# Stage seams, constant TensorE products and the order of attention's maxima in a two-layer transformer kernel

**Profile.** How to read it: one execution, slowest core, us unless ns; L and a number is a source line. 1 busy time by engine, 2 the same in 40 slices (tenths; PEclk the granted TensorE clock), 3 DMA queues, 4 the chain that set the end, 5 groups by cost and what they waited for, 6 DMA issues and landing times. The chain is left out here.

```text
span 616.5 us, 12624 instructions
## 1 busy us (share of the span) xinstructions
PE 533.1 (86%) x4504; PEld 387.2 (63%) x4504; DVE 465.6 (76%) x1052; ACT 355.2 (58%) x610; POOL 228.7 (37%) x237
## 2 busy tenths in 40 slices
PE   1599999885999998996899999879998988878992
PEld 1478788663444444475788766558885666566761
DVE  4988877878888888165788789846656699966985
ACT  3647735433777777723877468645535455522883
POOL 2244423467500001001222147643432166662575
PEclk9889999997899999997999999989996699999997
DMA  8600001656500000001000001104555000010133
GB/s 293 233 1 0 1 20 50 160 136 158 168 3 2 1 2 1 7 0 60 1 0 2 1 27 43 51 17 112 146 146 145 1 3 2 2 39 4 56 99 120
DMA packets 41861, 35.64 MB, mean 58 GB/s; under 512 B 3409, under 2 KB 38609, under 8 KB 41809
## 3 DMA queue, kind: packets, MB, share of 16 engines
q1 hardware_dynamic: 40272, 30.75, 17.5%
q0 software_dynamic: 1536, 4.20, 2.4%
HBM read 16.06 MB, written 2.10 MB: 29 GB/s over the span
## 5 line engine op out<-in xcount | busy, mean ns | idle before, releaser
L1368 DVE TENSOR_REDUCE mx<-ps 128x2 f32<-128x512 f32 x128 | 82.0, 684 | 9.8 <-PE ps L552 8.4
L1673 POOL TENSOR_TENSOR rstd<-ve,powers 128x2 f32<-128x2 f32 x32 | 25.8, 808 | 164.2 <-DVE ve L1268 164.1
L991 ACT ACTIVATE work<-ps,small 128x1024 f32<-128x1024 f32 x64 | 71.1, 1115 | 24.9 <-PE ps L692 24.2
L655 PE MATMUL ps<-work,vaug 128*32 128x256 f32 (+1 forms) x1024 | 73.0, 384 | 9.4 <-DVE vouts L1445 7.2
L526 PE MATMUL ps<-late,stacks 128*128 128x256 f16 x512 | 62.1, 276 | 10.1 <-DVE stacks L1313 10.1
L512 PE MATMUL ps<-late 128*128 128x256 f16 x512 | 61.6, 280 | 7.6 <-DVE late L1304 4.7
L891 ACT ACTIVATE stacks<-ps,b1s 128x256 f32<-128x256 f32 x128 | 51.3, 468 | 22.0 <-PE ps L512 19.4
L512 PEld LDWEIGHTS ps<-late 128*128 128x128 f16 x512 | 50.3, 100 | 18.4 <-issue 11.2
L526 PEld LDWEIGHTS ps<-late,stacks 128*128 128x128 f16 x512 | 50.5, 99 | 17.3 <-DVE stacks L1313 8.8
L575 PE MATMUL ps<-turned_x,wqk 128*128 128x256 f32 x256 | 60.6, 382 | 0.7 <-ACT turned_x L873 0.7
L1313 DVE SCALAR_TENSOR_TENSOR stacks<-stacks,small 128x1024 f16<-128x1024 f32 x32 | 49.7, 1553 | 14.7 <-ACT stacks L899 14.5
(11 more groups left out here) (145 smaller groups left out, 1155.5 us busy)
## 6 DMA issues: line engine op xcount, KB each, us to landing
stacks<-ropes SPq DMA_DIRECT2D x128, 128.0 KB, 2.7
table<-in_c_tables SPq DMA_DIRECT2D x4, 512.0 KB, 8.2
out_x<-x SPq DMA_DIRECT2D x7, 256.0 KB, 2.2
x<-in_L_attn_x SPq DMA_DIRECT2D x1, 1536.0 KB, 11.3
wqkv<-in_L_attn_w_qkv SPq DMA_DIRECT2D x2, 768.0 KB, 7.0
stacks<-in_w1T SPq DMA_DIRECT2D x1, 1024.0 KB, 5.0
stacks<-in_w2T SPq DMA_DIRECT2D x1, 1024.0 KB, 7.7
vouts<-in_gatewT SPq DMA_DIRECT2D x1, 626.0 KB, 4.0
```

The lines of the kernel that those rows point to most:

```text
L655: m = nc.tensor.matmul(to[32 * g:32 * g + 32, cols], vaug[:, p, j, h, :], rhs, start=(j == 0), stop=(j == TT - 1), tile_position=(0, 32 * g))
L991: nc.scalar.activation(probs[:, q % 2, j], ps[:, 2 + 2 * j:4 + 2 * j, :].rearrange("p a (b n) -> p (a b) n", b=2), ACT.Exp, scale=sc(S_SCA ...
L1368: V.tensor_reduce(mx[:, p, j, 8 * e + pair:8 * e + pair + 2], bank(base + e, 2, T), AX.X, ALU.max).then_inc(max_done, 1)
```

**Old kernel.**

- time, median of three: 614.87 us
- profiled execution: its own time: 618.25 us
- profiled execution: span in the trace: 616.5 us
- mean granted TensorE clock: 0.954 of full
- busy: TensorE products: 533.1 us (86%)
- busy: VectorE: 465.6 us (76%)
- busy: ScalarE: 355.2 us (58%)
- busy: GpSimd: 228.7 us (37%)

**Reference program.**

```python
x = x + 0.5 * ffn(layernorm(x))          # ternary weights: w1q, w2q = clip(round(w / mean|w|), -1, 1)
                                         # gelu(x @ w1q.T + b1) @ w2q.T + b2, hidden width 1024
x = x + attention(layernorm(x))          # 16 heads of 16, rotary q and k, softmax over 256, w_proj
x = x + 0.5 * ffn(layernorm(x))
x = x + 0.5 * gate(layernorm(x))         # argmax over 626 scores; a row of vector_pool, or the normed x if it is the last
x = x + retention(layernorm(x))          # 16 heads, scores times a decay mask (no softmax), group norm, silu(x @ w_g), w_proj
x = x + 0.5 * gate(layernorm(x))
```

**Change tried.** Seven things are changed together.

- Start: the identity and b1 are fetched first, w1 in two halves; the largest |b1| is taken from the 128 x 8 tile and spread by TensorE; both first batches are normed before the weights are quantised; the first low half of the gelu goes ahead of VectorE's other work, and the first down product waits for its weights part by part.
- `hold_clock(n, bank)` issues n constant 128x128x128 float32 products into a bank that is free: before the first down product, at attention's entry, in each batch of the retention and in the output stages.
- Attention: `max_parts` runs on GpSimd (batch 0 still on VectorE, now ahead of the last rotation); the first scores and their maxima run eight units ahead in place of four; the gate's bias preparation on GpSimd is spread over three batches.
- Project 0: the norms' statistics run up to four batches ahead (`kept_norm`), in place of two.
- The last rotation: its high part (ScalarE) is moved behind the next stage's first exponentials or copies, and in project 1 its sum goes to GpSimd; the retention's first scores wait for their own banks only.
- Scaling the second tables moves from output 0 to ffn 1.
- Gate 0's last update is done by VectorE within project 1, without the scaling on ScalarE.

The diff, cut to its core:

```diff
+FIRSTS_AHEAD = 8
...
             def summed_late(r, b):
-                return r == 0 and b >= NB // 2
+                return b >= (NB // 2, NB - 1)[r]
...
-            sp.dma_start(w1raw, a["w1T"].rearrange("(k p) n -> p k n", p=P)).then_inc(in_w1, 16)
+            sp.dma_start(ident[:], a["c_ident"]).then_inc(in_ident, 16)
+            sp.dma_start(b1s[:], a["b1P"]).then_inc(in_b1, 16)
             sp.dma_start(x[:, 0:2 * TT, :], x_d[:, 0:2 * TT, :]).then_inc(in_first, 16)
-            sp.dma_start(ident[:], a["c_ident"]).then_inc(in_ident, 16)
-            sp.dma_start(b1s[:], a["b1P"]).then_inc(in_small, 16)
+            w1_d = a["w1T"].rearrange("(k p) n -> p k n", p=P)
+            for half in range(2):
+                sp.dma_start(w1raw[:, :, w1_half(half)], w1_d[:, :, w1_half(half)]).then_inc(in_w1[half], 16)
...
+            def hold_clock(times, to, first_col=0):
+                for _ in range(times):
+                    nc.tensor.matmul(bank(to)[:, first_col:first_col + P], ones[:], ones[:], start=True, stop=True)
...
# TensorE, ffn: down product
+                    first = r == 0 and isinstance(b, int) and b == 0
+                    if first and j == 0:
+                        hold_clock(12, 7)
                     if j == 0:
                         wait(pe, x_ready, b + (u * NB - 1))
-                        if r == 0:
-                            pe.wait_ge(w2_quantized, FT // 2)
-                        pe.wait_ge(hl_done, n * 2 + 2 + START)
+                        if not first:
+                            pe.wait_ge(hl_done, n * 2 + 2 + START)
                     for ft in range(FT):
+                        if first and j == 0 and ft % 2 == 0:
+                            pe.wait_ge(w2_quantized, ft // 2 + 1)
+                            if ft % 4 == 0:
+                                pe.wait_ge(hl_done, ft // 4 + 1 + START)
...
# TensorE, attend
                 wait(pe, max_done, 2 * PAIRS)
-                turn_max(0, 0)
+                pe.wait_ge(multiplied, 3 * (NB - 1))
                 stack_landed(pe, 0, 1)
                 for f in range(4):
+                    if f == 2:
+                        hold_clock(5, 6)
+                        turn_max(0, 0)
                     for i in range(2):
                         first_half(1, f, i, 0)
+                hold_clock(5, 6)
+                pe.wait_ge(multiplied, 3 * NB)
...
-                    ahead = iter([(1, f) for f in range(4, 2 * PAIRS)] + [(2, f) for f in range(4)])
+                    begun = 4 if b == 0 else FIRSTS_AHEAD
+                    ahead = iter([(1, f) for f in range(begun, 2 * PAIRS)] + [(2, f) for f in range(FIRSTS_AHEAD)])
...
                             unit(u)
+                            if b == 0 and u >= 8 + 4 - FIRSTS_AHEAD:
+                                extra = first()
+                                for i in range(2):
+                                    extra(i)
...
# TensorE, retain
                 def weigh(b, p, q):
+                    if b == 0 and q == 0:
+                        hold_clock(4, 7)
+                    elif q == 0:
+                        wait(pe, o_kept, (b + NB) * QUADS)
+                        hold_clock(2, 6, T)
...
-                pe.wait_ge(multiplied, 2 * NB * 3)
-                pe.wait_ge(vg_kept, 3 * NB)
...
# TensorE, output
+                if r == 1:
+                    hold_clock(4, 5)
...
                         if b == NB - 1:
+                            hold_clock(3, 5)
                             turn_next("output", r)
-                    if r == 0 and b == 3:
-                        spread_max(1)
...
# ScalarE: the last rotation's high part
-                    if preceding(b):
-                        high(b - 1)
+                    if preceding(b) and b < NB:
+                        high(r, b - 1)
...
# ScalarE, attend
                         exps(b, 0)
+                    if isinstance(b, int) and b == 0:
+                        high(0, NB - 1)
...
# VectorE, first_setup
-                statistics(0, 0, 0)
-                moments(0, 0, 0)
-                dve.wait_ge(totalled, 1)
-                threshold(bank(7)[:, 0:1])
-                normalise(0, 0, 0)
-                quantize_w1(0)
-                statistics(0, 1, 1)
-                moments(0, 1, 1)
-                low(0, 0)
-                quantize_w1(1)
-                normalise(0, 1, 1)
-                quantize_w1(2)
-                quantize_w1(3)
-                dve.wait_ge(in_small, 48)
-                link(V.tensor_reduce(sc(16), b1_all, AX.X, ALU.max, apply_absolute_value=True))
+                largest_bias()
+                for b in range(2):
+                    statistics(0, b, b)
+                    moments(0, b, b)
+                gelu_scales()
+                for b in range(2):
+                    normalise(0, b, b)
+                low(0, 0)
+                dve.wait_ge(totalled, 1)
+                threshold(bank(7)[:, 0:1])
+                for q in range(FT // 2):
+                    quantize_w1(q)
                 low(1, 1)
...
# VectorE, ffn
+                    if first and r == 0:
+                        gelu_low(b, p, 0)
                     for norm_l, norm_b in ahead:
                         statistics(norm_l, norm_b, p)
                         moments(norm_l, norm_b, p)
...
                         quantize_w2(2)
                         quantize_w2(3)
+                        gelu_low(b, p, 1)
...
# VectorE, project
-                    if after_next(b):
+                    if r == 0:
+                        for ahead in ((3, 4) if b == 0 else (b + 4,) if b < NB // 2 else ()):
+                            kept_norm(l, ahead, ahead % 2)
+                        for half in range(2):
+                            for f in early_firsts(b, half):
+                                maxima(0, 0, f, f + 1, 6)
+                        if b == NB - 1:
+                            max_parts(0, 0)
+                    elif after_next(b):
...
                     if present(b) and not (r == 1 and b == 0):
                         multiply(b, r)
+                    if r == 1 and b == 1:
+                        add_last(0, NB - 1, 1)
...
# VectorE, attend
-                max_parts(0, 0)
                 maxima(1, 1, 0, 4)
...
-                        maxima(b + 1, 1 - p, 4, 12)
+                        maxima(b + 1, 1 - p, 4 if isinstance(b, int) and b == 0 else FIRSTS_AHEAD, 16)
                     if preceding(b):
                         divide(b - 1, (0,))
-                    if following(b):
-                        maxima(b + 1, 1 - p, 12, 16)
-                        max_parts(b + 1, 1 - p)
+                    if after_next(b):
+                        dve.wait_ge(m_step, b * 3 + 2)
+                        maxima(b + 2, p, 0, 4)
                     if preceding(b):
                         divide(b - 1, (1,))
                     if after_next(b):
-                        maxima(b + 2, p, 0, 4)
+                        maxima(b + 2, p, 4, FIRSTS_AHEAD)
...
# GpSimd, attend (max_parts is the same code with G for V, and waits for m_turned of the batch before)
                     if following(b):
                         augment(b + 1, 1 - p, 0)
-                    if b == 0:
-                        gate_bias()
-                    else:
+                    if b > 0:
                         reorder(1, b - 1)
+                    if following(b):
+                        max_parts(b + 1, 1 - p)
+                    if b < 3:
+                        gate_bias(b)
```

More of the change, by code:

```diff
@@ L214, in macaron_kernel @@
         scores = part(work, 0, [TT, NS])
-        b1_all = part(work, 0, [F])
         repl = part(work, 8192, [2, TT, D])
@@ L227, in macaron_kernel, with kept_count, w1_half @@
         kept_shift = sb("kept_shift", [P, 2, TT])
+        def kept_count(l, b):
+            return KEPT_NORMS.index(l) * (NB - 2) + b - 1
+        def w1_half(half):
+            return slice(F // 2 * half, F // 2 * (half + 1))
         def mv_of(l, b, p):
-            return gate_mv[:, b % 4] if l in GATE_NORMS else mv[:, p]
+            return kept_mv[:, b % 4] if l in KEPT_NORMS else mv[:, p]
         def rstd_of(l, b, p):
-            return gate_rstd[:, b % 4] if l in GATE_NORMS else rstd[:, p]
+            return kept_rstd[:, b % 4] if l in KEPT_NORMS else rstd[:, p]
         def w1_part(q):
@@ L342, in summed_late, with last_of_gate @@
         def summed_late(r, b):
-            return r == 0 and b >= NB // 2
+            return b >= (NB // 2, NB - 1)[r]
+        def last_of_gate(b):
+            return isinstance(b, int) and b == NB - 1
         def last_of_all(b, r):
@@ L499, in up @@
                     pe.wait_ge(xl_ready, n + 1)
+                    if r == 0 and isinstance(b, int) and b == 0:
+                        turn(1, 1)
                     for q in range(FT // 2):
@@ L506, in up @@
                         wait(pe, gelu_done, n * 4 + (q - 3))
```

(110 more changed lines are left out.)

145 lines of the change are left out of this document (58 added, 87 removed).

**Forecast.** The prediction took TensorE (86% busy) and VectorE (76%) to bound the kernel in turn, so each seam counts by itself. Its terms, -3 -5 -6 -4 -2 +3 = -17 us, gave 598 us, from 589 to 608.

**Effect.** The kernel now needs 3.4% less time.

| | before | after |
|---|---|---|
| time, median | 614.87 us (first three runs; 619.19 over four) | 596.62 us (596.35 to 596.99, four runs) |
| ratio to before | | 0.9659, 95% interval 0.9561 to 0.9757 |
| profiled execution: time, span | 618.25, 616.5 us | 596.35, 594.5 us |
| mean granted clock | 0.954 | 0.981 |

By this ratio the change is faster by 3.4%; it compares the means, and leaves out the run of 628.27 us, which was in a slower state (the medians 614.87 and 596.62 alone give 3.0%). The kernel before scatters (614.73 to 628.27 us) and the one after hardly does. The traced execution of before is itself 3.4 us over its first median, so the traces differ by 22.0 us and those medians by 18.3.

A forecast was written before the change was run, and what follows sets the result against it.

The forecast's parts named there:

- attention's entry: Start of attention: maximum's parts before the last rotation, batch 1's first scores filling TensorE's 5.7 us wait; 5 us saved.
- the prologue: First feed-forward: norms before the weights land, smaller b1 reduction, gelu's low half earlier, down product by parts; 6 us saved.
- the retention: Retention's entry, granted clock 0.65: constant products hold the clock for some seven quads; 4 us saved, the least sure term.
- the other seams: Tables' scale moved out of the output stage, last gate update and last rotation put off; together 2 us saved.
- VectorE was expected to limit soon after the clock was full: Retention: with both products at full clock, VectorE soon limits at roughly 2.2 us a quad against 2.85.
- the first scores of batch 1 would fill the gap: Attention's entry: these scores occupy TensorE where it waited 5.7 us for the maximum's parts; within the 5 us term.
- the down product by parts: First feed-forward: the down product starts by parts, one of the changes behind the 6 us term.
- Attention's steady part: Attention's batches: the maximum's four small operations leave VectorE, TensorE's own work stays; 3 us saved over the stage.
- its wait for the division: Attention: TensorE's 7.2 us wait for the division should shrink; within the 3 us term.
- The 3 us set aside for constants and slower GpSimd steps: Added cost of constant products in steady batches and slower GpSimd steps: some 3 us.
- the way to 608 us: Rival: clock not held, GpSimd's maximum operations late each batch; 11 us less some 4, about 608 us; within 2%: 0.23.

**Why the prediction held, and which of its steps failed.**

The forecast was 598 us (589 to 608), and 596.62 was measured, 0.9659 of the time before. The mechanisms were right in part, and that the total held was luck: two terms that were too large, attention's entry and the prologue, were balanced by two that were too small, the retention and the other seams.

The outright cause of the gain is TensorE's clock and its stalls at stage boundaries, not attention. Two parts carry most of it, each shown by a run. The constant products in the retention are worth 5.9 us: without any constants the changed kernel took 601.26 us, with those of the retention alone 595.35 (the two were timed apart, which can be 1 us of it; their traces differ by 6.0 us over the retention's scores). Gate 0's last update, taken off ScalarE's queue, is worth 6.3 us: with it put back the kernel took 602.92 us against 596.62.

- The retention, forecast at 4 us and least sure, came to 7.2 us in the trace and 5.9 us in the runs: under-sized. The mechanism was right. The granted clock over the retention's scores rose from 0.86 (stretches at 0.50, the 1.2 GHz level) to 1.00 (2.4 GHz), and the scores went from 72.4 to 65.2 us. VectorE was expected to limit soon after the clock was full, at 2.2 us for each of the units of four heads (quads). In the first two batches it did so less: their eight quads took 15.2 us in place of 22.2, which is 1.9 us a quad, and VectorE was busy 5.96 of 8 us there (456 to 464 us), against 7.40 of 8 later (504 to 512 us). The rival, that the clock holds because TensorE idles less at the retention's entry, fell: with the old entry put back and the constants kept, the clock stayed at 1.00 and the time at 596.43 us. That the gate passes half the pulses by default and recent activity opens it is what the Trainium skill says in "TensorE: Matmul & The Clock Gate", under "What's actually happening"; by that rule work without use can pay, and the retention's trace agrees (0.88 without constants, 1.00 with them).
- The other seams, forecast together at 2 us, were the largest miss. The last update of gate 0 alone brought 6.3 us. In the kernel before, ScalarE's scaling of the gathered rows waited 3.10 us for the DMA, the copy of the values stood behind it in ScalarE's program, and TensorE waited 3.86 us for that copy. TensorE's waits before listed it (3.9 us), and the forecast didn't cost it. With the update put back the clock was also about 0.8 from 396 to 412 us, in place of 1.00, which is the likely part above 3.9 us. Project 0, for whose new order of norms the forecast had no term, gave 3.7 us: the norms' statistics of late batches no longer stand ahead of the maxima and the rotation on VectorE, and batches 4 and 5 take 8.1 and 6.6 us in place of 9.5 and 9.0. Attention's tail and output 0, which the scaling of the second tables left, took 4.0 us less (25.3 us with the constants and without them), and ffn 1 with gate 0, which now hold it, 2.6 us more: the wait was in good part moved. Before, TensorE idled 3.23 us in output 0 beside that scaling; now the scaling stands on VectorE from 330.33 to 333.08 us, ahead of the last low half of the gelu, for which TensorE waits 3.36 us in place of 1.09, and the clock is 0.79 from 336 to 344 us. What project 0 and this move gave is read from the traces; no run isolates them.
- Attention's entry, forecast at 5 us, gave 0.1. The step that failed is that the first scores of batch 1 would fill the gap. TensorE no longer waits 5.7 us for the maximum's parts (0.6 now), but another wait took its place. The parts stand ahead of the last rotation on VectorE, and their last subtraction took 2.04 us beside GpSimd, so that the rotation starts 2.1 us after the projection's last product in place of 0.1. Behind the rotation stand the maxima of batch 1's first scores; they free the banks for the next scores, and TensorE now waits 2.64 us for them. Then come five constants, 2.50 us long. Here they don't lift the clock: it is 0.74 from 145 to 153 us with them and 0.77 without. With all constants outside the retention left out, the transposed scores started 2.7 us sooner and the kernel took 595.35 us, 1.3 less, which is little beyond the scatter of kernels timed apart.
- The prologue, forecast at 6 us, gave 2.2. Two steps failed. First, w1 is fetched behind the identity and x, and VectorE's threshold, which needs all of it, came at 13.06 us in place of 9.48. From the threshold to the end of batch 0's second low half VectorE then took 16.1 us in place of 22.3, 6.2 less, and the later threshold took back 3.6. (Part of the 6.2 is norm work that now runs ahead of the threshold, while the weights are under way; no run separates the two.) Second, the down product by parts and the twelve constants ahead of it were never built: their condition asks for a batch number known at build time, and batch 0's down product lies in the pipeline's loop. The trace has its first constant at 137.2 us, and TensorE still waits 4.8 us for that low half (6.9 before).

The prologue's first transfers and thresholds in the kernel before:

```profile
6.29 1.91 ACT L1133 ACTIVATE stacks<-stacks 128x2048 f32<-128x2048 f32 x1 [4.06 <-DMA stacks<-in_w1T]
...
9.48 0.15 DVE L1173 TENSOR_SCALAR small<-ps 128x1 f32<-128x1 f32 x1
...
30.52 1.27 DVE L1313 SCALAR_TENSOR_TENSOR stacks<-stacks,small 128x1024 f16<-128x1024 f32 x1
```

and in the kernel after:

```profile
8.28 1.06 ACT L1195 ACTIVATE stacks<-stacks 128x1024 f32<-128x1024 f32 x1 [6.05 <-DMA stacks<-in_w1T]
...
10.79 1.06 ACT L1195 ACTIVATE stacks<-stacks 128x1024 f32<-128x1024 f32 x1 [1.36 <-DMA stacks<-in_w1T]
...
13.06 0.15 DVE L1236 TENSOR_SCALAR small<-ps 128x1 f32<-128x1 f32 x1
...
27.90 1.27 DVE L1388 SCALAR_TENSOR_TENSOR stacks<-stacks,small 128x1024 f16<-128x1024 f32 x1
```

TensorE's waits at attention's entry and at the end of ffn 1 in the kernel after:

```profile
142.10 0.39 PE L588 MATMUL ps<-stacks 64*128 64x256 f16 x2 [2.64 <-DVE mx L1446]
...
339.09 2.42 PE L562 MATMUL ps<-late,stacks 128*128 128x256 f16 x16 [3.36 <-DVE stacks L1388]
```

and the wait at the end of ffn 1 in the kernel before:

```profile
349.15 1.91 PE L526 MATMUL ps<-late,stacks 128*128 128x256 f16 x16 [1.09 <-DVE stacks L1313]
```

- Attention's steady part, forecast at 3 us: with the maximum's parts back on VectorE and the first scores four units ahead the kernel took 598.97 us, 2.35 more, of which its trace puts 1.4 us into attention, and from before to after the stage shrank by 1.1 us. So the term was rather too large. TensorE's own products set this stage (14.65 of 15.5 us busy before, 14.91 after), as the forecast said, and its wait for the division shrank only from 7.2 to 5.5 us.
- The 3 us set aside for constants and slower GpSimd steps: the constants outside the retention cost some 1.3 us, and GpSimd's four small operations were no burden. So the way to 608 us, on which the clock isn't held and the parts of the maximum come late in every batch, was not taken: the clock was 1.00 in the retention, and TensorE waited for the parts once, for 0.6 us.

**What to carry to other kernels.**

Look at the granted clock of each stage beside TensorE's busy share: a stretch that is fully busy at a clock of 0.5 after a short stall hides several microseconds, and a few products without use in the gap ahead of it and along the stretch can buy them back, while the same products in a stretch that stays at the lower clock anyway are pure cost. In one engine's program, move whatever waits for a DMA behind the operations that another engine needs, and count the clock lost after the wait along with the wait. When work is moved to clear one wait, look at what the engine waits for next, and see in the trace that a condition on a loop's batch number really produced the instructions.

**What the runs showed of the hardware.**

- A gap of 1.01 us ahead of one values product was followed by about 17 us at a granted clock of 0.5, in which TensorE hardly idled; with four float32 constant products (1.16 us) in that gap, and two in each later batch, the clock was 1.00 throughout the retention. Which of the two sets of constants does it wasn't tried.
- The same kernel doesn't lose the same to the clock each time: executions of the kernel before had mean clocks from 0.952 to 0.971, and their times ran with it (620.0 to 611.07 us).
- GpSimd took 0.24 to 0.31 us for each of the maximum's four small operations, against 0.19 to 0.22 us on VectorE where GpSimd didn't hold it up.
- A 128x64 subtraction on VectorE took 2.04 us beside GpSimd's 2.15 us operation and ended with it (139.12 and 139.04 us). In the Trainium skill's "SBUF — State Buffer", section "SBUF: two separate sides", VectorE (for an operation with two inputs in SBUF, as this one) and GpSimd share a port pair that one of them holds for a whole instruction; this pair of records agrees with it. The two, in the kernel after:

```profile
137.08 2.04 DVE L1460 TENSOR_TENSOR mparts<-mrest,mparts 128x64 bf16<-128x64 f32 x1
...
136.89 2.15 POOL L1827 TENSOR_TENSOR ropes<-turn,ropes 128x1024 f16<-128x1024 f32 x1 [1.17 <-ACT ropes L988]
```
